# Holding the first weight loads until the last input piece has landed

**Profiler page.** How to read it: one execution, slowest core, us unless ns; L and a number is a source line. 1 busy time by engine, 2 the same in 40 slices (tenths; PEclk the granted TensorE clock), 3 DMA queues, 4 the chain that set the end, 5 groups by cost and what they waited for, 6 DMA issues and landing times.

```text
span 1057.0 us, 16751 instructions; the slowest of 8 cores (1051.4 to 1057.0 us)
## 1 busy us (share of the span) xinstructions
PE 963.0 (91%) x5248; PEld 464.4 (44%) x5248; DVE 678.1 (64%) x989; ACT 476.1 (45%) x544; POOL 264.8 (25%) x140
## 2 busy tenths in 40 slices
PE   2677768898999999999999999999999999999996
PEld 2566634343333333334444444444444444444443
DVE  1278867787767666654888865555557997442444
ACT  1056677788998999994253111111111641000001
POOL 2455543122222122200010032222223224422200
PEclk9999979999999999999999999999999999999999
DMA  8999921788789879857778444444447714744033
GB/s 268 338 337 337 336 76 41 271 286 299 264 283 313 302 272 345 298 175 226 260 283 313 192 159 160 159 159 142 146 152 261 257 45 172 261 152 149 19 160 159
DMA packets 34498, 233.32 MB, mean 221 GB/s; under 512 B 3952, under 2 KB 4976, under 8 KB 6768
## 3 DMA queue, kind: packets, MB, share of 16 engines
q1 hardware_dynamic: 31536, 220.72, 59.8%
q10 hardware_dynamic: 2736, 10.49, 2.8%
q0 software_dynamic: 144, 1.05, 0.3%
HBM read 219.65 MB, written 12.58 MB: 220 GB/s over the span
## 4 chain that ended last, share of the span: by engine, by line
PE 67%; DVE 11%; DMA 11%; issue 6%; ACT 2%; POOL 2%; DVEq 0%; SPq 0%; ACTq 0%; POOLq 0%
PE ps L803 18%; PE ps L890 16%; PE ps L624 11%; DMA ring<-x_pc 10%; PE ps L648 10%; PE ps L860 4%; PE ps L749 3%; PE ps L664 3%; DVE ring L1154 2%; DVE sc L1195 1%; ACT e L1429 1%; POOL xT L415 1%; DVE hTi L1259 1%; DVE y L1181 1%; DVE yt L1181 1%
## 5 line engine op out<-in xcount | busy, mean ns | idle before, releaser
L1429 ACT ACTIVATE e<-ps,negB 128x1024 bf16<-128x1024 f32 (+2 forms) x288 | 289.1, 1043 | 39.1 <-PE ps L624 26.8
L469 POOL TENSOR_SCALAR wq<-ring 128x2048 bf16<-128x2048 int32 x64 | 127.1, 1996 | 408.6 <-DVE ring L1154 200.1
L803 PE MATMUL ps<-xqA,wq 128*128 128x512 bf16 x1024 | 222.0, 379 | 0.7 <-ACT xqA L1462 0.7
L624 PE MATMUL ps<-q,kf 128*128 128x512 bf16 (+1 forms) x576 | 166.4, 364 | 17.1 <-ACT e L1429 11.2
L890 PE MATMUL ps<-wq,hT 128*128 128x512 bf16 x768 | 165.9, 379 | 0.0
L648 PE MATMUL ps<-e,zt 128*128 128x512 bf16 (+1 forms) x576 | 162.9, 365 | 3.1 <-ACT e L1429 2.6
L803 PEld LDWEIGHTS ps<-xqA,wq 128*128 128x128 bf16 x1024 | 100.1, 98 | 120.8 <-issue 1.1
L1493 ACT ACTIVATE rl<-ps 128x512 f32<-128x512 f32 x64 | 38.2, 597 | 179.3 <-PE ps L803 163.5
L458 POOL CAST wob<-ring 128x2048 bf16<-128x2048 f32 x32 | 61.1, 1911 | 223.6 <-DMA ring<-wo_pc 99.7
L890 PEld LDWEIGHTS ps<-wq,hT 128*128 128x128 bf16 x768 | 75.1, 98 | 90.6
L749 PE MATMUL ps<-wp,q 128*128 128x512 bf16 x512 | 112.3, 379 | 0.0
(11 more groups left out here) (159 smaller groups left out, 991.4 us busy)
## 6 DMA issues: line engine op xcount, KB each, us to landing
ring<-w_pc SPq DMA_DIRECT2D x128, 1024.0 KB, 6.9
ring<-x_pc SPq DMA_DIRECT2D x32, 1024.0 KB, 14.4
ring<-wo_pc SPq DMA_DIRECT2D x32, 1024.0 KB, 9.5
out_own<-y SPq DMA_DIRECT2D x7, 1024.0 KB, 4.2
y<-x_own SPq DMA_DIRECT2D x5, 1024.0 KB, 8.2
y<-x_dram ACTq DMA_DIRECT2D x4, 1024.0 KB, 8.9
x_dram<-yt ACTq DMA_DIRECT2D x3, 1024.0 KB, 13.4
yt<-x_own SPq DMA_DIRECT2D x2, 1024.0 KB, 23.6
```

The lines of the kernel that those rows point to most:

```text
L469: p.tensor_scalar(wq[n % 8][:], ringi[SLOT[("wf", n)]][:], 1.0, -1.0, op0=ALU.min, op1=ALU.max).then_inc(pool4_, 1)
L624: i = e.matmul(ps[:, at0 + o_:at0 + o_ + w], Kf[:, ko:ko + P], rhs, start=True, stop=not p_.diag)
L803: i = e.matmul(bank(bnk), wq[n % 8][:, k % 4 * 512 + b * P:k % 4 * 512 + (b + 1) * P], ap3(xqA, half * 4 * D + k * P, [[OWN * D, P], [D, 4 ...
L1429: a.activation(E[k % 3][:, 0:p_.width], ps[:, at0:at0 + p_.width], AF.Exp, scale=CSC, bias=negB[:, p_.n:p_.n + 1]).then_inc(act2, 1)
```

**Timings so far.**

| | us |
|---|---|
| time, median of 3 runs | 1057.06 (1056.85 to 1057.65) |
| the profiled execution's own time | 1058.54 |
| its span, slowest core (core 7) | 1057.0 |
| spans of the eight cores | 1051.4 to 1057.0 |
| TensorE busy in the span | 963.0 (91%) |
| VectorE, ScalarE, GpSimd busy | 678.1, 476.1, 264.8 |
| share of the ending chain: TensorE, DMA, VectorE | 67%, 11%, 11% |
| x pieces in that chain | 10% of the span |

**Computes.**

```python
cq  = norm(x @ w_dq); q = cq @ w_uq                 # 16 heads of 96 + 32 (rope)
ckv_kr = x @ w_dkv                                  # 128 latent + 64 rope columns
ckv = norm(ckv_kr[..., :128]); kv = ckv @ w_ukv     # 4 key/value heads
attn = softmax(mask(q @ k.T / sqrt(128))) @ v
x = layernorm(x + attn @ w_o)                       # w_o: 4096 x 2048
h = square(relu(act_quant(x) @ weight_quant(w_up).T))
x = layernorm(x + act_quant(h) @ weight_quant(w_down).T)
# weight_quant(w): s = mean(|w|); clip(round(w / s), -1, 1) * s
```

**Change tried.** In the loop that issues the first 112 pieces, the queue waits for the landing of x 31 ahead of the issue of `wo` 0. Everything behind it in the queue is issued later by as much; order and buffers stay.

```diff
                 for item in STREAM[:N5]:
+                    if item == ("wo", 0):
+                        landed(s, ("x", 31))
                     if item[0] == "x" and item[1] < 4:
```

**After the run.** About level: a run takes 0.39% more time than it did.

The changed kernel takes 1061.4 us (median of 6 runs, 1059.34 to 1062.22), the kernel before on the same chip 1057.01 us (6 runs, 1056.37 to 1057.65). The ratio is 1.0039, with a 95% interval of 1.0026 to 1.0052: it is slower, by 4.4 us at the medians.

The account below looks back on a forecast made before the run. The prediction took the x pieces to bound the kernel at 113 to 129 us. A small lead carried by TensorE, with the weights' delay swallowed by slack, summed to minus 0.3 us: 1057.06 to 1056.8 us, range 1054.8 to 1058.6.

Parts of the forecast that it names:

- x 31 lands 0 to 1 us earlier: Load queue at 113 to 129 us: without weight pieces behind it, the last x piece gains 0 to 1 us.
- Half a microsecond of that lead: TensorE at the last casts: earlier x 31 alone gives at most 0.34 us, with x 30 perhaps half a microsecond.
- The five pieces land by about 144 us: Weight queue: wo 0 issued at about 126.7 us; five pieces at 2.83 us each take about 14 us.
- 18 us of slack: GpSimd reads the first wo piece only at 162.3 us, so some 18 us swallow the weight pieces' delay.
- the price of the burst: Weight queue: wo 0 and four pieces behind it come late in a burst; slack swallows the delay, no cost.
- The route given for a slower end: Queue's pause never made up; about 4 us passes through weight stream into attention: 1061 us; slower by over 0.2%: 0.09.

**Why the prediction was wrong.**

The prediction was 1056.8 us, no measurable change, within 1054.8 to 1058.6 us; the kernel took 1061.4 us. The main cause is one load that the prediction did not look at: `wuvf`, the 512 KB weight that turns the latent into values. The five weight pieces, held back and issued together, are under way when ScalarE's queue loads it, and it then takes 10.35 us instead of 6.7 us (medians of eight cores). GpSimd works on it ahead of the squares that TensorE sums for the softmax bounds (the key norms), so TensorE waits 1 to 3 us there, and its granted clock falls to half behind the wait. With the weights held until `wuvf` had landed too, that load took 3.3 us and the loss was gone (0.9992 of before). With no hold at all, but `wuvf` issued so late that it came as late as in the change, the kernel took 1.0061 of the time of before (1.0031 to 1.0091), and its lowest time stood 4.5 us above the lowest of before. Removing the lateness removes the loss, and lateness alone makes it.

- **The queue serves its pieces nearly in order, and x 31 lands 0 to 1 us earlier.** Nearly right. From the issue of x 31, the last x piece, to its cast it takes 13.1 us instead of 13.5 us (medians). The last cast starts 1.6 us earlier in the trace, as the pieces ahead of it gain as well, so the size was put somewhat low.
- **Half a microsecond of that lead might be carried to the end by TensorE.** It does not show: with the weights held until `wuvf` had landed, so that it was not late, the time is 0.9992 of before, with 1 inside the interval.
- **The five pieces land by about 144 us, and 18 us of slack swallow their delay.** The slack was there, though the 144 us do not follow from their own terms: 126.7 us and 14 us make 140.7 us. On the slowest core the transfers ended at 147 us, and the first `wo` cast, at 163.7 us, came long after. A further delay of the pieces, until `wuvf` had landed, cost nothing either.
- **The step that failed** is the price of the burst, put at nothing because the slack of the moved pieces covers it. The sum asked when the readers of the moved pieces need them. It did not ask what else is transferred in the stretch that they moved into. The stretch of 127 to 147 us held another load, of half a megabyte, with little slack: GpSimd already stood idle 0.58 to 1.85 us for it before the change, and TensorE reached the key norms only 0.9 to 1.8 us (median 1.4) after GpSimd's squares were done. The change let GpSimd take up `wuvf` 3.7 us later, counted from the last x cast; less the 1.4 us, that makes 2.3 us, and from the last x cast to the key norms the cores lost 2.4 us. Up to TensorE's first product with this weight they lost 1.6 us more, with the clock low. No run changed the clock alone, but before the change seven cores at full clock took 31.2 us from the key norms to that product, and the one whose clock fell there, without that wait, took 32.1 us. Against these 4.0 us stands the lead of 1.6 us from the earlier x pieces, at the median core; the three slowest cores, one of which sets the time, lost 2.5 to 2.9 us between the key norms and that product, with the clock low for longest.
- **The route given for a slower end**, a pause that is never made up in the weight stream, at 1061 us, names nearly the measured time, but by luck: the runs exclude its path, as a longer pause, until `wuvf` had landed, cost nothing.

The Trainium skill, "DMA: Bandwidth & Descriptors", section "Queues, rings and completion order", says that each transfer engine goes round the queues that have work for it, one packet at a time. The traces agree that the two queues share, though no run here shows by what unit: the same 512 KB took 3.3 us on an empty queue, 6.7 us beside the tail of the weights and 10.35 us beside the burst.

**What to carry to other kernels.**

Before moving a transfer, list every transfer of the stretch that it moves into, on all queues, with the slack of each one's reader; the slack of the moved transfer says nothing about them. A load for which an engine already stands idle is the first to look at: here it was 0.58 to 1.85 us of idle time before the change, and 4.2 to 5.5 us after it. If a hold is wanted, release it behind the small urgent load, and check on the trace that a load issued later has really landed later.

**What the runs showed of the hardware that was not expected.**

A later issue can land as early: the 512 KB load issued 4.65 us later (140.36 us instead of 135.71 us on core 7) landed in 3.3 us instead of 6.7 us (medians over the cores), as the weights were nearly through by then (a DMA share of 0.14 from 140 to 141 us on that core). GpSimd took it up 16.0 us after the last x cast instead of 15.9 us. And behind a wait of TensorE of 1 to 3 us, in a stretch where it was little busy, 1.6 us more were lost at the median core, with the granted clock at 0.50 to 0.59 for 9 us (156 to 165 us) on the slowest core. The clock can fall there without that wait, too: it was at 0.57 from 156 to 160 us on one core of the kernel before.
